# A six-layer decoder in one launch: five vector operations move to GpSimd, banded attention in one instruction per batch, the setup beside the first front layer

## The chip, the cores and the metric

The kernel runs on one core of a Trainium2 chip. The metric is the device time of one execution in microseconds, as the median of three runs: 1279.81 us before (1278.04 to 1280.41).

The engines are named as the profile names them: PE (TensorE), DVE (VectorE), ACT (ScalarE), POOL (GpSimd), and SP (SyncE, which issues transfers). Each works through its own instructions in their order and waits on semaphores.

## The reference, cut to what matters

Thirty-two sequences of 128 tokens of width 128 pass through six layers, each followed by a residual sum and a layer norm.

```
x = norm(x + scan_layer(x))        # W_in, causal convolution, silu, softplus delta, recurrence, gate, W_out
x = norm(x + banded_attention(x, ctx))   # 16 heads of width 8, window of 16 keys
x = norm(x + experts(x))           # 2 of 8 experts and a shared one
x = norm(x + self_attention(x))    # causal, one head
x = norm(x + cross_attention(x, ctx, mask))
x = norm(x + quantised_ffn(x))     # rmsnorm, rounding to 8 bits, ternary weights, gelu

# the recurrence, for each of 16 states n, over time t, for 256 channels:
#   h = h * exp(delta * A[n]) + delta * B[n] * u ;   y = y + h * C[n]
#   result (y + u * D) * silu(res) @ W_out
# the banded attention, for each head:
#   softmax over 16 earlier keys of (q . k) / sqrt(8), times v
```

## The kernel before, in words

The 32 sequences are worked in eight groups of four (`G`, `NB`), so a tile is 128 channels by 512 columns (four sequences of 128 tokens), or twice that for the two halves of the 256 inner channels. A group passes through seven layers of code: `front` (projection, convolution, delta), `scan` with `gates` (the recurrence and the silu gate), `keys` and `window` (banded attention and the gating of the experts), `experts` (experts and self-attention), and `cross` (cross-attention and the quantised network).

The groups are staggered. `run` calls `at_once` once for each stage: in a full stage the scan of group g+3 stands beside the front of g+4, the window of g+2, the experts of g+1 and the cross of g. There is one stage with the front alone, then eight with a scan (numbered 0 to 7 here; the three full ones from 4 to 6 are the passes of a hardware loop), then three without a scan: window, experts and cross; experts and cross; cross alone. Each layer is a generator per engine that yields between steps, and `together` merges them on each engine by the table `SLOTS`, which holds for every stage the place of each layer's steps. So `SLOTS` alone sets the order on each engine around the change.

A scan step n (lines 1204 to 1233) is on DVE a product `drive` (L1208), the scan itself (L1219, `state`) and a product `read` (L1232). POOL adds `read` to `y_sum` (L429), ACT makes the exponential `decay` of the next step (L895), and PE spreads B and C over the partitions into `b_ps` and `c_ps`. `read` and `decay` have two buffers, so that the read of step n waits for the sum of step n-2.

Between two groups DVE runs `start_group` (L1195 to L1201): a copy `bc_split`, the sum `delta` (L1199) and the product `du` (L1201), which the next drive needs. `window_layer` on DVE begins with the gate `y_sum * g_res` (L1242), which PE's W_out product waits for. For each of four sequences it then takes, in two halves of eight heads, a maximum (L1266) and a subtraction (L1268) from PSUM, one half for each score bank. ACT takes the exponential of each half (L947), PE turns it (L610), ACT copies it (L951), PE multiplies it with the values (L618), and DVE divides (L1253, L1255). POOL makes `k_heads` (L438) for each sequence.

`weigh` scales the self-attention's weights on DVE (L1179), and `cross` makes the sum `x5b` there (L1410), which is used only near the layer's end (L1434).

The setup stands ahead of everything. SP issues all 39 weight loads on one queue and after them the first `x_in`; all engines wait for all of them (`LOADED`). Then PE turns eight weight matrices (L454), multiplies for means (L461, L462) and turns the quantised weights (L469), while DVE makes the constants. Only then does the front of group 0 start (L484, convolution L493, `bc` L499, delta L507).

## Time and profile before

| what | before |
|---|---|
| median of three runs | 1279.81 us (1278.04 to 1280.41) |
| the profiled execution | 1277.91 us |
| its span, first to last instruction | 1276.4 us |
| mean granted clock of PE | 0.831 of full speed |
| busy: DVE, PE, ACT, POOL | 1065.7, 888.7, 809.9, 553.4 us |
| first scan starts | 71.5 us |
| last scan starts | 1058.4 us |

The span of the profiled execution is 1.5 us below its own time, and that time is 1.9 us below the median. Busy time of an engine is the union of its instructions, and an instruction that is held by another engine counts as busy while it is held, so a long duration of one that is otherwise short is a wait inside.

### The profile page before, as it was taken

How to read it: one execution, taken by the hardware profiler on the slowest of the kernel's cores; microseconds unless marked ns; L12 is line 12 of the kernel's file. 1: busy time of each engine (PE TensorE's matmuls, PEld its weight loads, DVE VectorE, ACT ScalarE, POOL GpSimd, SP SyncE). 2: the span in 40 equal slices, each digit the busy share in tenths (PEclk: the TensorE clock that was granted, in tenths of full speed). 3: DMA queues.
4: the chain of work that ended last, by engine and by line, in shares of the span. 5: the costliest groups of instructions: out<-in, count | busy, mean ns of one | idle time of the engine just before them, and what ended most of it. 6: DMA issues, size and time to landing. Idle time of an engine off the chain costs nothing. (4 is left out here: it accounts for less than half of the span.)

```text
span 1276.4 us, 15811 instructions
## 1 busy us (share of the span) xinstructions
PE 888.7 (70%) x5648; PEld 425.1 (33%) x5662; DVE 1065.7 (83%) x1505; ACT 809.9 (63%) x1174; POOL 553.4 (43%) x207
## 2 busy tenths in 40 slices
PE   0645378368947995689658984897487867887652
PEld 0311133123423443344323442343233333434241
DVE  2489999788999999999999999999999885555544
ACT  0255266356856797588849874878586764766633
POOL 3058677346633662456244825374527424200000
PEclk9967599578978997799869975999697867988985
DMA  6000000000000000000000000000000000000000
GB/s 149 8 8 1 8 9 2 0 9 9 1 1 8 12 2 0 25 12 1 1 25 10 0 0 16 18 0 0 0 17 12 1 0 9 12 1 11 8 9 9
DMA packets 29289, 13.56 MB, mean 11 GB/s; under 512 B 7512, under 2 KB 28848, under 8 KB 29232
## 3 DMA queue, kind: packets, MB, share of 16 engines
q1 hardware_dynamic: 21840, 10.52, 3.1%
q10 hardware_dynamic: 7392, 2.29, 0.7%
q8 instruction: 34, 0.56, 0.2%
q14 instruction: 23, 0.19, 0.1%
HBM read 10.71 MB, written 2.10 MB: 10 GB/s over the span
## 5 line engine op out<-in xcount | busy, mean ns | idle before, releaser
L429 POOL TENSOR_TENSOR y_sum<-y_sum,read 128x1024 f32<-128x1024 f32 x128 | 466.8, 3647 | 438.5 <-DVE read L1232 437.4
L1219 DVE TENSOR_TENSOR_SCAN state<-decay,drive 128x1024 f32<-128x1024 f32 x128 | 309.0, 2414 | 2.0 <-issue 1.0
L895 ACT ACTIVATE decay<-delta,a_neg 128x1016 f32<-128x1016 f32 x128 | 144.2, 1137 | 68.3 <-DVE state L1219 42.9
L1208 DVE TENSOR_TENSOR drive<-du,b_ps 128x1024 f32<-128x1024 f32 x128 | 155.6, 1215 | 10.5 <-PE b_ps L533 7.9
L816 ACT ACT_TABLE_LOAD x122 | 156.5, 1283 | 2.9 <-PEq L1460 0.8
L1232 DVE TENSOR_TENSOR read<-state,c_ps 128x1024 f32<-128x1024 f32 x128 | 155.3, 1213 | 0.7
L536 PE MATMUL c_ps<-bc_split,sel 96*128 96x512 bf16 x128 | 60.5, 472 | 119.8 <-DVE read L1232 119.6
L438 POOL TENSOR_TENSOR k_heads<-kT,head_mask 128x1280 f32<-128x1280 f32 x32 | 76.6, 2392 | 118.5 <-ACT kT L918 75.7
L687 PE MATMUL two_ps<-x,w_up 128*128 128x512 f32 x128 | 75.0, 669 | 15.9 <-DVE ak L1334 15.9
L536 PEld LDWEIGHTS c_ps<-bc_split,sel 96*128 96x128 bf16 x128 | 13.3, 104 | 187.3 <-DVE read L1232 160.3
L1334 DVE TENSOR_TENSOR ak<-aq,two_ps 128x512 f32<-128x512 f32 x64 | 43.3, 677 | 34.7 <-PE two_ps L692 34.6
L533 PE MATMUL b_ps<-bc_split,sel 96*128 96x512 bf16 x128 | 58.9, 460 | 16.7 <-DVE bc_split L1197 13.1
L982 ACT ACTIVATE aq<-two_ps,up_col 128x512 f32<-128x512 f32 x64 | 44.0, 687 | 39.3 <-PE two_ps L687 39.0
L601 PE MATMUL win_ps<-k_heads,qT 64*32 64x512 f32 x512 | 68.9, 608 | 0.0
L493 PE MATMUL last_ps<-xT,w_conv 128*128 128x512 f32 x128 | 60.9, 621 | 0.7 <-ACT xT L843 0.7
L689 PE MATMUL two_ps<-ak,w_down 128*128 128x512 f32 x112 | 60.2, 621 | 0.0
L1266 DVE TENSOR_REDUCE top<-win_ps 128x8 f32<-128x512 f32 x64 | 43.5, 679 | 17.9 <-PE win_ps L601 17.9
L610 PE MATMUL win_ps<-ident,probs 128*128 128x128 f32 x256 | 41.9, 299 | 23.7 <-ACT probs L947 23.5
L951 ACT ACTIVATE pT<-win_ps 128x512 f32<-128x512 f32 x64 | 37.6, 596 | 28.5 <-PE win_ps L610 27.9
L947 ACT ACTIVATE probs<-probs 128x512 f32<-128x512 f32 x64 | 38.0, 625 | 13.3 <-DVE probs L1268 13.0
L1268 DVE TENSOR_TENSOR probs<-win_ps,top 128x512 f32<-128x512 f32 x64 | 44.3, 692 | 2.2
L610 PEld LDWEIGHTS win_ps<-ident,probs 128*128 128x128 f32 x256 | 31.6, 151 | 41.3 <-ACT probs L947 34.3
(316 smaller groups left out, 1794.8 us busy)
## 6 DMA issues: line engine op xcount, KB each, us to landing
x_in<-in_x SPq DMA_DIRECT2D x8, 256.0 KB, 2.8
ctx_win<-in_ctx SPq DMA_DIRECT2D x8, 256.0 KB, 2.8
out_x<-out_tok SPq DMA_DIRECT2D x8, 256.0 KB, 2.2
ctx_tok<-in_ctx ACTq DMA_DIRECT2D x7, 256.0 KB, 2.9
last_tiles<-in_L_attn_conv_w SPq DMA_DIRECT2D x1, 512.0 KB
w_up<-in_L_ffn_up_w SPq DMA_DIRECT2D x1, 512.0 KB
w_down<-in_L_ffn_down_w SPq DMA_DIRECT2D x1, 512.0 KB
last_tiles<-in_L_ffn_w SPq DMA_DIRECT2D x2, 256.0 KB
```

The source lines that it names most:

```text
L429: pool.tensor_tensor(y_sum[:], y_sum[:], read[:, n % 2], ALU.add).then_inc(sem("y_sum"), 1)
L438: pool.tensor_tensor(k_heads[:], kT[:, b].unsqueeze(1).broadcast_to([P, PAIRS, PAD + L]), head_mask[:].unsqueeze(2).broadcast_to([P, PAIRS ...
L493: mm = pe.matmul(bank[:], w_conv[:, k, h * P:(h + 1) * P], xT[:, :, k:k + L], start=(k == 0), stop=(k == TAPS - 1))
L536: pe.matmul(c_ps[:], sel[:, NS + n], bc_split[:], start=True, stop=True).then_inc(sem("c_ps"), 1)
L601: mm = pe.matmul(win_ps[u][QB * c:QB * c + QB, :], qT[rows_u, b * L + QB * c:b * L + QB * c + QB], k_heads[rows_u, :, QB * c:QB * c + KW], ...
L610: mm = pe.transpose(win_ps[u][:, i * P:(i + 1) * P], probs[:, 2 * pair:2 * pair + 2].rearrange("p h k -> p (h k)"), ident[:])
L687: pe.matmul(two_ps[1][:], w_up[:, i - 1], x2[:], start=True, stop=True).then_inc(sem("up_ps"), 1)
L816: act.preload_act_table_set(name)
L895: act.activation(decay[:, n % 2, :, 1:], delta[:].rearrange("p h (b t) -> p (h b) t", b=NB)[:, :, 1:], ACT.Exp, scale=a_neg[:, n:n + 1]).t ...
L1208: dve.tensor_tensor(drive[:], du[:], b_ps[:].unsqueeze(1).broadcast_to(both), ALU.mult).then_inc(sem("drive"), 1)
L1219: dve.tensor_tensor_scan(state[:, n % 2].rearrange("p h t -> p (h t)"), decay[:, n % 2].rearrange("p s t -> p (s t)"), drive[:].rearrange( ...
L1232: dve.tensor_tensor(read[:, n % 2], state[:, n % 2], c_ps[:].unsqueeze(1).broadcast_to(both), ALU.mult).then_inc(sem("read"), 1)
```

## The change

Five operations go from DVE to POOL: `delta`, `du`, the gate, the scaling of `self_w`, and `x5b`. `bc_split` stays on DVE, as the last step of `front`. In the banded attention the two score banks become one tile `win_both`, and maximum, subtraction and exponential take all 16 heads of a sequence at once. Beyond these words the change also rebuilds the setup. The loads are split over the queues of SP and ACT into those of the front, of the preparation and late ones; the front of group 0 waits for the first sort alone; and the preparation of the other weights becomes a layer `prep` that is merged with the front of group 0. All tables of `SLOTS` are new.

```diff
 SLOTS = {
     "pool": {
-        "scan": (0, 2, 4, 5, 6, 8, 9, 11, 12, 13, 14, 15, 16, 17, 18, 19),
-        "window": (1, 3, 7, 10),
+        "window": (0, 3, 5, 12, 16),
+        "scan": (1, 2, 4, 6, 7, 8, 9, 13, 14, 15, 17, 18, 19, 21, 23, 26),
+        "cross": (10, 11),
+        "front": (20, 22),
+        "experts": (24, 25),
     },
...
-    at_once(front=front(0, first=True))
+    at_once(front=front(0, first=True), prep=prep())
...
-        win_ps = [ps(f"win_ps{i}", [P, T]) for i in range(2)]
+        win_both = ps("win_both", [P, 2, T])
+        win_ps = [win_both[:, i] for i in range(2)]
...
+        front_loads = [
+            (cw_row.rearrange("p c k -> p (c k)"), rows(conv_w.rearrange("c o k -> (c o k)"))),
+            (w_dt[:], W_dt.rearrange("(h p) n -> p h n", p=P)),
+        ]
+        front_loads_act = [
+            (w_xi, W_in[:, 0:DI]), (a_neg[:], rows(A_log)), (w_x[:], W_xproj.rearrange("(h p) n -> p h n", p=P)),
+            (cb_col[:], halves(conv_b)), (bdt_col[:], halves(b_dt)), (d_col[:], halves(D_param)),
+        ]
...
+            sp.dma_start(x_in[:], x_g[0]).then_inc(sem("x_in"), 16)
+            for dst, src in front_loads:
+                sp.dma_start(dst, src, allow_slow_non_contiguous=True).then_inc(sem("front_in"), 16)
...
@@ gpsimd @@
+            def front_layer(g, first=False, beside_cross=False):
+                pool.wait_ge(sem("sp_ln"), g + 1)
+                if not first:
+                    pool.wait_ge(sem("decay"), g * NS)
+                pool.tensor_tensor(delta[:], sp_abs[:], sp_relu[:], ALU.add).then_inc(sem("delta"), 1)
+                yield
+                pool.wait_ge(sem("delta"), g + 1)
+                if not first:
+                    pool.wait_ge(sem("drive"), g * NS)
+                pool.tensor_tensor(du[:], delta[:], xi[:], ALU.mult).then_inc(sem("du"), 1)
...
             def window_layer(g, first=False):
+                pool.wait_ge(sem("y_sum"), g * NS + NS)
+                pool.wait_ge(sem("g_res"), g * HALVES + HALVES)
+                pool.tensor_tensor(y_sum[:], y_sum[:], g_res[:], ALU.mult).then_inc(sem("y_gated"), 1)
...
+            def experts_layer(g, first=False):
+                pool.wait_ge(sem("self_step"), g * 3 + 3)
+                pool.tensor_tensor(self_w[:], self_w[:], self_sum[:].unsqueeze(2).broadcast_to([P, NB, L]), ALU.mult
+                                   ).then_inc(sem("self_w"), 1)
...
+            def cross_layer(g, first=False, last=False, beside_gates=True, beside_front=True):
+                pool.wait_ge(sem("x5"), g + 1)
+                pool.tensor_tensor(x5b, x5, b2_row[:].unsqueeze(1).broadcast_to([P, NB, D]), ALU.add).then_inc(sem("x5b"), 1)
...
@@ tensor @@
                 def turn(b, u):
-                    pe.wait_ge(sem("probs"), g * (2 * NB) + 2 * b + u + 1)
+                    pe.wait_ge(sem("probs"), g * NB + b + 1)
...
@@ scalar @@
+            for dst, src in front_loads_act:
+                act.dma_start(dst, src, allow_slow_non_contiguous=True).then_inc(sem("front_in"), 16)
+            for dst, src in prep_loads_act:
+                act.dma_start(dst, src, allow_slow_non_contiguous=True).then_inc(sem("weights_in"), 16)
...
-                    for u in range(2):
-                        yield
-                        table(EXP_LN)
-                        act.wait_ge(sem("xs_shift"), g * (2 * NB) + 2 * b + u + 1)
-                        p = probs[:, u * PAIRS:(u + 1) * PAIRS]
-                        act.activation(p, p, ACT.Exp, scale=float(HD) ** -0.5).then_inc(sem("probs"), 1)
+                    yield
+                    table(EXP_LN)
+                    act.wait_ge(sem("xs_shift"), g * NB + b + 1)
+                    act.activation(probs[:], probs[:], ACT.Exp, scale=float(HD) ** -0.5).then_inc(sem("probs"), 1)
...
@@ vector @@
-                    for u in range(2):
...
+                    s = win_both[:].rearrange("p u (h k) -> p (u h) k", k=KW)
+                    dve.wait_ge(sem("xs_ps"), g * (2 * NB) + 2 * b + 2)
+                    dve.tensor_reduce(top[:], s, X, ALU.max).then_inc(sem("xs_top"), 1)
+                    dve.wait_ge(sem("xs_top"), g * NB + b + 1)
+                    dve.tensor_tensor(probs[:], s, top[:].unsqueeze(2).broadcast_to([P, HEADS, KW]), ALU.subtract
+                                      ).then_inc(sem("xs_shift"), 1)
```

How the order moves at three places. The first is PE in the setup, where the work on the first group begins. Before:

```order
L462 MATMUL win_ps<-out_bias,mean_w 128x3
L469 MATMUL win_ps<-ident_b,w_q 128x128 x4
L469 MATMUL two_ps<-ident_b,w_q 128x128 x4
L484 MATMUL last_ps<-ident,x_in 128x128 x4
L493 MATMUL last_ps<-xT,w_conv 128x512 x8
L499 MATMUL last_ps<-xi,w_x 96x512 x2
L507 MATMUL last_ps<-xi,w_dt 128x512 x4
```

Now, from PE's first product on:

```order
L539 MATMUL last_ps<-ident,x_in 128x128 x4
L550 MATMUL last_ps<-xT,w_conv 128x512 x8
L556 MATMUL last_ps<-xi,w_x 96x512 x2
L507 MATMUL win_both<-ident,last_tiles 128x128 x2
L507 MATMUL two_ps<-ident,last_tiles 128x128
```

The transposes of `x_in` (L484, now L539) and the convolution (L493, now L550) moved ahead of the turning of the weights (L507, then L510 to L517), which now stands between the `bc` product (L556) and the delta product (L564).

The second is DVE where one scan ends and the next begins (stages 2 and 3, written out ahead of the loop). Before:

```order
L1232 TENSOR_TENSOR read<-state,c_ps 128x1024
L1348 SCALAR_TENSOR_TENSOR resid_two<-two_ps,out_bias,x 128x512
L1197 COPY bc_split<-bc_next 96x512
L1199 TENSOR_TENSOR delta<-sp_abs,sp_relu 128x1024
L1201 TENSOR_TENSOR du<-delta,xi 128x1024
L1160 TENSOR_TENSOR x<-resid_two,squares_two 128x512
L1242 TENSOR_TENSOR y_sum<-y_sum,g_res 128x1024
L1208 TENSOR_TENSOR drive<-du,b_ps 128x1024
L1219 SCALAR_TENSOR_TENSOR state<-decay,drive 128x1024
```

Now:

```order
L1301 TENSOR_TENSOR read<-state,c_ps 128x1024
L1270 COPY bc_split<-bc_next 96x512
L1411 SCALAR_TENSOR_TENSOR resid_two<-two_ps,out_bias,x 128x512
L1381 TENSOR_TENSOR attT<-win_both,comb_split 96x512
L1384 CAST qT<-attT 96x512
L1387 TENSOR_TENSOR att<-attT,qT 96x512
L1244 TENSOR_TENSOR x<-resid_two,squares_two 128x512
L1277 TENSOR_TENSOR drive<-du,b_ps 128x1024
L1288 SCALAR_TENSOR_TENSOR state<-decay,drive 128x1024
```

`delta`, `du` and the gate are gone from between the last `read` and the next `drive`, and the splitting of the experts' weights (`attT`, `qT`, `att`) has come in there.

The third is POOL at the end of scan 0. Before:

```order
L429 TENSOR_TENSOR y_sum<-y_sum,read 128x1024 x17
L438 TENSOR_TENSOR k_heads<-kT,head_mask 128x1280
L429 TENSOR_TENSOR y_sum<-y_sum,read 128x1024
L438 TENSOR_TENSOR k_heads<-kT,head_mask 128x1280
L429 TENSOR_TENSOR y_sum<-y_sum,read 128x1024 x3
```

Now:

```order
L463 TENSOR_TENSOR y_sum<-y_sum,read 128x1024 x13
L447 TENSOR_TENSOR delta<-sp_abs,sp_relu 128x1024
L463 TENSOR_TENSOR y_sum<-y_sum,read 128x1024
L452 TENSOR_TENSOR du<-delta,xi 128x1024
L463 TENSOR_TENSOR y_sum<-y_sum,read 128x1024 x2
L468 TENSOR_TENSOR y_sum<-y_sum,g_res 128x1024
```

`delta` stands behind the thirteenth sum of the scan, `du` behind the fourteenth, and the gate behind the sixteenth, ahead of the next group's sums.

## Rows read from the trace of the kernel before

**Rows 1.** page, part 1: busy time, share of the span and instructions of each engine

```profile
PE 888.7 (70%) x5648; PEld 425.1 (33%) x5662; DVE 1065.7 (83%) x1505; ACT 809.9 (63%) x1174; POOL 553.4 (43%) x207
```

**Rows 2.** busy time by stretch: stretch, length, then PE, PEld, DVE, ACT, POOL

```profile
659.10:793.27 134.17, 104.96 (x703) 51.68 (x704) 128.41 (x180) 100.84 (x146) 66.06 (x20) 0.86 0.03 8
...
1061.00:1124.00 63.00, 55.65 (x460) 27.77 (x460) 28.34 (x70) 40.79 (x63) 13.52 (x6) 0.87 0.04 10
```

**Rows 3.** timeline of the start, all engines: start, length, engine, line, operation, idle before

```profile
18.94 0.98 SPq L325 DMA_DIRECT2D last_tiles<-in_L_ffn_w  x2
...
25.34 0.23 DVE L1091 CAST ident_b<-ident 128x128 bf16<-128x128 f32 x1 [25.34 <-DMA last_tiles<-in_L_ffn_w]
...
28.13 2.17 DVE L1097 TENSOR_TENSOR w_conv<-last_tiles 128x256 f32<-128x256 f32 x4
...
31.99 0.66 PE L454 MATMUL win_ps<-ident,last_tiles 128*128 128x128 f32 x2 [31.99 <-DVE a_neg L1104]
...
35.46 0.57 PE L462 MATMUL win_ps<-out_bias,mean_w 128*128 128x3 f32 x2
...
44.81 1.11 PE L484 MATMUL last_ps<-ident,x_in 128*128 128x128 f32 x4 [4.57 <-DVE w_t L1140]
...
46.68 8.69 PE L493 MATMUL last_ps<-xT,w_conv 128*128 128x512 f32 x16 [0.75 <-ACT xT L843]
...
70.22 1.22 DVE L1208 TENSOR_TENSOR drive<-du,b_ps 128x1024 f32<-128x1024 f32 x1
```

**Rows 4.** timeline of DVE in one pass of the loop: four of the five operations

```profile
793.47 1.21 DVE L1199 TENSOR_TENSOR delta<-sp_abs,sp_relu 128x1024 f32<-128x1024 f32 x1
...
794.72 1.23 DVE L1201 TENSOR_TENSOR du<-delta,xi 128x1024 f32<-128x1024 f32 x1
...
797.01 1.23 DVE L1242 TENSOR_TENSOR y_sum<-y_sum,g_res 128x1024 f32<-128x1024 f32 x1
...
836.53 0.69 DVE L1410 TENSOR_TENSOR last_tiles<-last_tiles,b_row 128x512 f32<-128x512 f32 x1
```

**Rows 5.** the same timeline and, last, ScalarE's decay from the page's groups

```profile
824.36 0.68 DVE L1266 TENSOR_REDUCE top<-win_ps 128x8 f32<-128x512 f32 x1
...
827.01 1.21 DVE L1208 TENSOR_TENSOR drive<-du,b_ps 128x1024 f32<-128x1024 f32 x1
...
L895 ACT ACTIVATE decay<-delta,a_neg 128x1016 f32<-128x1016 f32 x128 | 144.2, 1137 | 68.3 <-DVE state L1219 42.9
```

**Rows 6.** lines L429 and L1219 (min/median/max), then POOL's and DVE's timeline around 818

```profile
L429 POOL TENSOR_TENSOR y_sum<-y_sum,read x128: 2342/4272/4304, 76.2 to 1063.0; 128x1024 f32<-128x1024 f32 x128
...
L1219 DVE TENSOR_TENSOR_SCAN state<-decay,drive x128: 2272/2284/4376, 71.5 to 1058.4; 128x1024 f32<-128x1024 f32 x128
...
818.46 2.35 POOL L429 TENSOR_TENSOR y_sum<-y_sum,read 128x1024 f32<-128x1024 f32 x1
...
818.68 4.28 DVE L1219 TENSOR_TENSOR_SCAN state<-decay,drive 128x1024 f32<-128x1024 f32 x1
```

**Rows 7.** timeline of DVE at the end of the first scan

```profile
137.60 2.28 DVE L1219 TENSOR_TENSOR_SCAN state<-decay,drive 128x1024 f32<-128x1024 f32 x1
...
147.93 3.26 DVE L1201 TENSOR_TENSOR du<-delta,xi 128x1024 f32<-128x1024 f32 x1
```

**Rows 8.** timelines after the last scan: POOL, DVE, then all engines

```profile
1058.60 6.77 POOL L429 TENSOR_TENSOR y_sum<-y_sum,read 128x1024 f32<-128x1024 f32 x2 [0.32 <-DVE read L1232]
...
1069.92 1.22 DVE L1242 TENSOR_TENSOR y_sum<-y_sum,g_res 128x1024 f32<-128x1024 f32 x1
...
1100.19 0.69 DVE L1266 TENSOR_REDUCE top<-win_ps 128x8 f32<-128x512 f32 x1 [0.46 <-PE win_ps L601]
...
1101.52 0.68 DVE L1266 TENSOR_REDUCE top<-win_ps 128x8 f32<-128x512 f32 x1
...
1102.96 0.63 ACT L947 ACTIVATE probs<-probs 128x512 f32<-128x512 f32 x1 [0.70 <-DVE probs L1268]
...
1105.81 0.29 DVE L1255 TENSOR_TENSOR att<-win_ps,norm 128x128 f32<-128x128 f32 x1
```

More of the change, by code:

```diff
@@ L62 @@
[L62 to L68 removed]
+        "cross": (0, 7, 16, 20, 21, 22, 33, 56, 63, 72, 73, 75, 76, 77, 80, 81, 83, 85, 89, 90, 92, 93, 97),
@@ L69 @@
+        "scan": (1, 2, 3, 9, 10, 24, 26, 30, 37, 38, 42, 47, 54, 55, 64, 71, 86),
+        "experts": (4, 14, 18, 23, 29, 32, 35, 40, 45, 60, 62, 84, 87, 88, 91, 94, 96, 99),
+        "window": (5, 8, 17, 19, 25, 27, 28, 31, 36, 39, 41, 44, 49, 50, 51, 57, 65, 67, 69, 74, 78, 79, 82, 95, 98, 100),
+        "gates": (6, 12, 13),
+        "keys": (11, 15),
+        "front": (34, 43, 46, 48, 58, 59, 61, 66, 70),
+        "prep": (52, 53, 68),
     },
     "dve": {
-        "window": (0, 9, 18, 19, 25, 30, 32, 33, 39, 42, 43, 44, 49, 50, 55, 56, 68, 74, 77, 79, 81, 82, 86, 88, 90),
@@ L77 @@
+        "cross": (10, 13, 20, 26, 38, 39, 64, 71, 74, 77, 78, 83, 88, 105, 108),
+        "window": (11, 22, 30, 36, 37, 48, 53, 54, 58, 66, 68, 75, 81, 85, 86, 87, 92, 107, 109, 110),
+        "experts": (14, 21, 24, 31, 35, 40, 47, 52, 62, 69, 90, 97, 106, 111),
+        "prep": (16, 91, 93, 94, 95, 96, 98, 99, 100, 103, 104),
+        "front": (59, 61, 63, 102),
     },
@@ L88, in together, with unused, run @@
         assert more == (left[name] > 0), name
-def unused(g, **where):
+def unused(*group, **where):
     return iter(())
-def run(engine, slots, front, scan, gates, keys, window, experts, cross, begin=lambda: None):
+def run(engine, slots, front, scan, gates, keys, window, experts, cross, prep, finish=lambda: None):
     def at_once(**layers):
-        begin()
         together(slots, layers)
-    at_once(front=front(0, first=True))
+        finish()
+    at_once(front=front(0, first=True), prep=prep())
     at_once(scan=scan(0, first=True), gates=gates(0, first=True), front=front(1))
@@ L1229, in scan_layer @@
                     dve.wait_ge(sem("state"), g * NS + n + 1)
[L1230 removed]
+                    if n >= 2 or not first:
                         dve.wait_ge(sem("y_sum"), g * NS + n - 1)
```

379 lines of the change are left out of this document (193 added, 186 removed).

## The prediction

> **What bounds the kernel now.** I read the busy times first, then the stretches stage by stage, then for each stage the timeline of the engine that has no time left. Over the whole span DVE is busy 83% and no other engine above 70% [rows 1], but three parts have different limits. In a pass of the loop DVE works 128.41 of 134.17 us [rows 2]: there DVE sets the pace, and what leaves DVE shortens the pass. The first 70 us hold no scan at all. All engines wait until 25.34 us for the last load, then the weights are prepared until 44.81, and only then does the front of group 0 run, to the first drive at 70.22 [rows 3]. The last 215 us, from 1061 to 1276.4, hold no scan either; in their first 63 us DVE works 28.34 and PE 55.65 [rows 2], so there the length of the chain from engine to engine counts and DVE's sum does not.
>
> **The setup.** This part of the change is not in its short description, and I expect about half the gain from it. Issuing a load costs the queue 0.49 us (two in 0.98), and the last one lands 25.34 - 19.92 = 5.4 us after its issue [rows 3]. After the change the front of group 0 waits for `x_in` and eight loads: three transfers on SP's queue and six on ACT's. Six issues are 2.9 us, landing 5.4 later: some 9 us with the start. Then the four products for the convolution's weights (2.17 us, the row at 28.13) and two small copies: the convolution can start at about 11.5 instead of 46.68. ACT's own 17 issues end at 17 x 0.49 = 8.3 us and hold up nothing that is ready earlier. From the convolution to the first drive it takes 70.22 - 46.68 = 23.5 us today. Now PE turns the weights between the `bc` and the delta product, 36.03 - 31.99 = 4.0 us [rows 3], and `delta` and `du` run on POOL, 2.35 each like its sums of as many elements [rows 6], against 1.21 and 1.23, with handoffs 2.5 more. That makes 11.5 + 23.5 + 4.0 + 2.5 = 41.5. DVE's preparation, from 36.03 to 44.81, now falls into times in which DVE waits for the front, but some of it stands ahead of the first drive, so I add 1.5 and take a first drive at 43: **-27 us**. Bounds: -30 if nothing of it shows, -11 if the front's loads share the transfer engines with the other 30 and land as late as today, near 25 us.
>
> **A full stage on DVE.** The five operations are 1.21, 1.23, 1.23 and 0.69 us [rows 4], and `self_w`, of the same 512 elements as `x5b`, I count at 0.69 too. The next instruction starts some 0.05 before the end of one, so they take 4.8 us of DVE's time: 1.2 each for `delta`, `du` and the gate, 0.6 each for `self_w` and `x5b`. Maximum and subtraction of a sequence take 827.01 - 824.36 = 2.65 us as four instructions of 512 elements. Two of 1024 are not in the trace; the drive, which reads PSUM too, takes 1.21 for 1024 [rows 5]. Two of them are 2.4, so 0.25 is saved per sequence and 1.0 per stage. Bounds: nothing, if a maximum over two banks costs as much as two over one, and 1.2. A full stage thus loses 5.8 us. Stages 3 to 6 are full in this sense: 23.2. Stage 1 has no experts and no cross (`delta`, `du`, gate, merging): 4.6; stage 2 no cross: 5.2; stage 7 has no next scan to prepare: 3.4. That sums to 36.4.
>
> **What it costs again: POOL in the way of the scan.** A sum on POOL has a median of 4.27 us, but a minimum of 2.34; a scan has a median of 2.28 and a maximum of 4.38. The two rows at 818 show why: the sum begins at 818.46 and takes 2.35, and the scan that begins 0.22 later takes 4.28 [rows 6]. Whichever begins second is held until the first is done. Mostly it is POOL, since the scan follows its `read` at once on DVE while POOL must be told; then nothing is lost. But where two POOL operations stand back to back, the second is there first, and the scan loses 2.0 us. That happens once in a pass today. POOL now gets 3 x 2.35 and, at half the elements, 2 x 1.2, or 9.5 us more per pass, and `delta` and `du` stand directly behind a sum. Against that, between their places DVE has much that does not collide (maximum over 2048 elements, drive, the gating), and a pass has 134 us for some 100 of scans, sums and head products. I take one more held scan in three of the seven stages 1 to 7, +6. Bounds: none more and today's gone as well, or one for each moved operation; both are rivals below. The Trainium skill ("SBUF — State Buffer", section "SBUF: two separate sides") states this as an exclusive lock: DVE instructions with two SBUF inputs, or in a two-port mode, share a port pair with GpSimd, and whichever starts first keeps it for its whole instruction. By that rule each of the five operations is a chance to hold a scan, and if each did, the time would be that of the slower rival below; on the form of the wait the trace agrees (4.28 against 2.28).
>
> Stage 0 I cost at nothing. There scan and sum fill the time alone: 2.28 for the scan and 2.34 for the sum [rows 6, 7], in turn, 4.6 us a step. `delta` and `du` find no gap, hold one scan each for 2.3, and so cost +4.6; DVE loses their 2.4 and the 2.0 that today's `du` is itself held by a sum (3.26 against 1.23) [rows 4, 7]. Bounds: -4.4 and +5. **Stages 0 to 7: -36.4 + 6 = -30 us.**
>
> **The three stages without a scan.** The chain counts here. The gate runs at 1069.92 to 1071.14, behind a layer norm's product in DVE's order, though the sums end at 1058.60 + 6.77 = 1065.37 [rows 8]. On POOL it can end at 1065.4 + 2.35 = 1067.7, 3.4 earlier; PE has work of other layers ahead of W_out, so I take -2. In the banded attention the halves overlap today: the first maximum begins at 1100.19, the second at 1101.52, the second exponential at 1102.96, and the sequence is done at 1106.1 [rows 8]. With both banks in one instruction the maximum waits for the second score, 1.3 us later; two instructions of 1.2 then end at 1103.9 instead of 1102.9 (1101.52 + 2 x 0.69), the exponential takes about 1.14 like a decay of 1016 elements [rows 5] instead of 0.63 and ends at 1105.1 instead of 1103.6, and the first half is no longer turned ahead of the second: 1.8 us per sequence, four sequences, +7. `self_w` takes 1.2 on POOL instead of 0.69, twice on the chain, +1.2 with handoffs. `x5b` leaves DVE's way to the rounding, -0.6. The new order of experts against window in the first of these stages can move some 4 us either way, and I count it as nothing. **Tail: +6 us**, bounds -4 and +12. In the stages with a scan the same 1.8 us are hidden behind scan steps on DVE; that cover is gone where PE waits for the exponential with a product for `b_ps` or `c_ps` queued behind it, and then DVE would wait for its next drive or read.
>
> **The sum.** -27 - 30 + 6 = -51: 1277.9 - 51 = 1226.9 for a profiled execution. The median of the runs lies 1.9 above the profiled one, which gives **1229 us**.
>
> **The rivals.**
> - *DVE no longer sets the pace.* DVE saves its 5.8 us and waits as long again, behind PE (held by the merged exponential) or behind held scans. Against it: PE is busy 104.96 and ACT 100.84 of 134.17 [rows 2], so neither is full. For it: all orders are new, and every engine waits in order. The stages then gain nothing: 1277.9 - 27 + 6 + 1.9 = 1259. Chance 0.15.
> - *The front's loads come late.* The large weights behind them take their share of the transfers. The setup saves 11 instead of 27: 1245. Chance 0.07.
> - *No held scans at all.* The new order avoids today's 2.0 per pass too: -36.4 - 14 instead of -30, near 1209. Chance 0.08.
> - *Slower: each moved operation holds a scan, and the sum pushed behind it holds the next.* In a full stage that costs 3 x (2.35 + 2.0) + 2 x 1.2 = 15.5 against 5.8 saved, +9.7 in seven stages, +68: 1277.9 + 68 - 27 + 6 + 1.9 = 1327. It decides from 8.8 us of holds in a stage, between four and five scans held where one is today. For it speaks the rows at 818; against it, that 128 sums run beside 128 scans today and all but a few wait without harm. Chance 0.04.
> - That the change does not do what it says: a part that stays serial in the setup would show as the second rival, and I give it nothing of its own.
>
> **How the numbers follow.** The forecast has 0.66. The range 1208 to 1258 reaches from the case without held scans nearly to that of no gain in the stages, and holds the late loads; outside lie about half of each of the outer two, the slower case and small remainders, 0.2 together. All cases but the slower one end more than 0.2% (2.6 us, about what a measurement of this kernel can tell from none) below today: faster 0.95, same 0.01, slower 0.04.
>
> **What would show it.** The first drive near 43 us, not 70; passes of the loop near 129 us; DVE without L1199, L1201, L1242, L1179 and L1410, with 32 maxima of about 1.2 us instead of 64 of 0.68; scans of 4.3 us at most twice in a pass; the last scan's end to the end of the span near 222 us. Wrong would be: passes still at 134 with idle time on DVE, a first drive after 50, or many long scans.

## The result, and the profile after

The changed kernel takes 1273.53 us, the median of 8 runs (1254.81 to 1275.65), against 1279.82 before (1278.04 to 1281.0). The ratio is 0.989 with a 95% interval of 0.9845 to 0.9935. The ratio is that of the faster runs alone, four of the eight with a mean of 1265.7 us, because the other four lie more than 1.5% above the fastest and count as slow. By the medians it is a gain of 6.3 us, by the ratio one of 14, where 50 were forecast; both lie above the stated range of 1208 to 1258. The profiled execution took 1271.63 us, its span 1269.9.

Split at the first drive and at the end of the last scan, as the prediction did it (before, and the forecast, stand beside it):

| part | before | forecast | after | change |
|---|---|---|---|---|
| start to the first drive | 70.2 | -27 | 44.4 | -25.9 |
| first drive to the last scan's end | 990.5 | -30 | 991.7 | +1.2 |
| last scan's end to the end | 215.7 | +6 | 233.9 | +18.2 |

The page of the changed kernel begins with the busy times, which answer to [rows 1]:

```profile
PE 914.6 (72%) x5648; PEld 438.6 (35%) x5662; DVE 1029.2 (81%) x1401; ACT 805.1 (63%) x1141; POOL 647.6 (51%) x247
```

DVE has 36.5 us less to do than before, and the kernel got 6 faster. POOL has 94 more, and PE, of which no product was added, is busy 26 us longer. The timeline of its start, the row of the convolution and, from DVE's timeline, that of the first drive [rows 3]:

```profile
13.13 8.98 PE L550 MATMUL last_ps<-xT,w_conv 128*128 128x512 f32 x16 [7.49 <-ACT xT L909]
...
44.37 1.22 DVE L1277 TENSOR_TENSOR drive<-du,b_ps 128x1024 f32<-128x1024 f32 x1
```

So the setup did what was forecast. Busy time by stretch, in the columns of [rows 2] and behind them PE's granted clock, the transfers' share and GB/s: one pass of the loop, stage 7, and the three stages without a scan:

```profile
643.51:780.21 136.70, 108.33 (x704) 52.24 (x705) 124.20 (x170) 100.58 (x143) 78.02 (x25) 0.86 0.03 8
915.92:1036.02 120.10, 92.00 (x619) 43.27 (x619) 110.77 (x132) 83.42 (x116) 67.72 (x20) 0.81 0.02 7
1036.02:1269.90 233.88, 159.97 (x925) 86.48 (x929) 108.51 (x290) 126.33 (x214) 20.86 (x12) 0.77 0.03 8
```

Here a pass is cut from drive to drive, not as in [rows 2]. Cut like this, the same pass took 135.4 us before, with 129.7 of them busy on DVE. So DVE works 5.5 us less than before, and the pass is 1.3 us longer. The waits of DVE in that pass (engine, line waited for: us in total, times, longest), first the longest one for PE before, then the four now:

```profile
DVE lg_top L1283 <- PE win_ps L662: 0.8, 1, 0.8
```

```profile
DVE ak L1394 <- PE two_ps L749: 2.9, 2, 2.4
DVE top L1326 <- PE win_both L658: 2.1, 2, 1.5
DVE lg_top L1343 <- PE win_both L719: 2.0, 1, 2.0
DVE drive L1277 <- PE b_ps L590: 1.8, 2, 1.3
```

DVE waits for PE, at four kinds of places. As a mean of the three passes these waits for PE are 8.2 us a pass, where they were 0.7 before. In the same pass, two instructions of DVE are held by POOL for more than a microsecond; the timelines of POOL and of DVE show the first:

```profile
664.17 2.32 POOL L475 TENSOR_TENSOR k_heads<-kT,head_mask 128x1280 f32<-128x1280 f32 x1 [5.53 <-ACT kT L985]
```

```profile
664.20 2.84 DVE L1253 TENSOR_TENSOR last_tiles<-last_tiles,cross_top 128x512 f32<-128x512 f32 x1
...
682.01 3.68 DVE L1288 TENSOR_TENSOR_SCAN state<-decay,drive 128x1024 f32<-128x1024 f32 x1 [0.54 <-issue]
```

The subtraction of 0.69 us begins 0.03 behind `k_heads` and ends 0.55 behind its end; the scan of 2.28 lies beside a sum. That is 2.15 + 1.40 = 3.6 us of holds in this pass; before it was 2.0 at the scan of [rows 6] and 1.7 at the same subtraction. So the holds did not grow. The idle time did.

### The profile page after: what moved, and what is told of

It is laid out like the page before. It is cut to its first block, busy times and chain, and to the rows that moved or that the text cites. A ratio compares the mean times of both kernels' runs of the same rounds, so it can differ in the third digit from the quotient of the medians.

```text
span 1269.9 us, 15757 instructions
## 1 busy us (share of the span) xinstructions
PE 914.6 (72%) x5648; PEld 438.6 (35%) x5662; DVE 1029.2 (81%) x1401; ACT 805.1 (63%) x1141; POOL 647.6 (51%) x247
## 4 chain that ended last, share of the span: by engine, by line
PE 40%; DVE 29%; ACT 15%; issue 11%; POOL 2%; ACTq 1%; DVEq 0%; another core or an unknown queue 0%; POOLq 0%
DVE state L1288 8%; DVE read L1301 5%; PE win_both L658 4%; PE last_ps L550 4%; PE two_ps L744 3%; ACT decay L962 3%; PE two_ps L746 3%; DVE drive L1277 2%; ACT L873 2%; PE win_both L649 2%; POOL y_sum L463 2%; PE win_both L667 2%; PE win_both L627 2%; PE last_ps L564 1%; DVE top L1326 1%
## 5 line engine op out<-in xcount | busy, mean ns | idle before, releaser
L463 POOL TENSOR_TENSOR y_sum<-y_sum,read 128x1024 f32<-128x1024 f32 x128 | 483.9, 3781 | 226.3 <-DVE read L1301 224.5
L1288 DVE TENSOR_TENSOR_SCAN state<-decay,drive 128x1024 f32<-128x1024 f32 x128 | 313.5, 2449 | 3.2 <-issue 2.6
L667 PE MATMUL win_both<-ident,probs 128*128 128x128 f32 x256 | 42.8, 314 | 54.4 <-ACT probs L1012 54.4
L481 POOL TENSOR_TENSOR self_w<-self_w,self_sum 128x512 f32<-128x512 f32 x8 | 8.3, 1040 | 140.5 <-DVE self_sum L1408 140.5
L590 PE MATMUL b_ps<-bc_split,sel 96*128 96x512 bf16 x128 | 58.4, 456 | 18.4 <-DVE bc_split L1270 11.5
L658 PE MATMUL win_both<-k_heads,qT 64*32 64x512 f32 x512 | 69.7, 615 | 0.0
L550 PE MATMUL last_ps<-xT,w_conv 128*128 128x512 f32 x128 | 61.9, 629 | 8.3 <-ACT xT L909 7.7
L1047 ACT ACTIVATE aq<-two_ps,up_col 128x512 f32<-128x512 f32 x64 | 44.0, 687 | 36.5 <-PE two_ps L744 35.9
L746 PE MATMUL two_ps<-ak,w_down 128*128 128x512 f32 x112 | 66.5, 680 | 0.0
L667 PEld LDWEIGHTS win_both<-ident,probs 128*128 128x128 f32 x256 | 33.5, 160 | 74.1 <-ACT probs L1012 69.4
L487 POOL TENSOR_TENSOR last_tiles<-last_tiles,b_row 128x512 f32<-128x512 f32 x8 | 10.2, 1274 | 94.8 <-DVE last_tiles L1433 94.8
L1326 DVE TENSOR_REDUCE top<-win_both 128x16 f32<-128x1024 f32 x32 | 38.9, 1217 | 13.7 <-PE win_both L658 13.5
L1016 ACT ACTIVATE pT<-win_both 128x512 f32<-128x512 f32 x64 | 36.6, 592 | 17.1 <-PE win_both L667 16.0
```

Of the source, the lines that this page charges most:

```text
L463: pool.tensor_tensor(y_sum[:], y_sum[:], read[:, n % 2], ALU.add).then_inc(sem("y_sum"), 1)
L550: mm = pe.matmul(bank[:], w_conv[:, k, h * P:(h + 1) * P], xT[:, :, k:k + L], start=(k == 0), stop=(k == TAPS - 1))
L658: mm = pe.matmul(win_ps[u][QB * c:QB * c + QB, :], qT[rows_u, b * L + QB * c:b * L + QB * c + QB], k_heads[rows_u, :, QB * c:QB * c + KW], ...
L667: mm = pe.transpose(win_ps[u][:, i * P:(i + 1) * P], probs[:, 2 * pair:2 * pair + 2].rearrange("p h k -> p (h k)"), ident[:])
L746: pe.matmul(two_ps[0][:], w_down[:, i - 2], hid_w[:], start=False, stop=False)
L1288: dve.tensor_tensor_scan(state[:, n % 2].rearrange("p h t -> p (h t)"), decay[:, n % 2].rearrange("p s t -> p (s t)"), drive[:].rearrange( ...
```

## The experiments

The kernels put the parts of the change together anew. Two orders are told apart: the *old* one, the tables of places of the kernel before, and the *new* one, those of the change. The old tables have no places on POOL for the five operations; they got there the places among the sums that the change gives them, and a merged step got the place of the second half. Other places were not tried. All have the new setup. The theories: A, the new order makes DVE wait; B, DVE no longer sets the pace, and what leaves it comes back as waiting; C, the moved operations end later or hold scans; D, the merged instructions hold PE; E, the new order gives the moved operations room and pays for it with DVE waiting for PE; F, the granted clock of PE is what makes a stretch long or short. The table puts the results together; a pass is the mean of stages 4 to 6, read as the distance from drive to drive, DVE's idle time is the pass less its busy time, and the last column runs from the first drive of stage 7 to the end.

| order, on POOL, heads | median us | pass | DVE busy + idle | stage 7 and tail |
|---|---|---|---|---|
| before the change | 1279.8 | 134.6 | 129.7 + 4.9 | 344.1 |
| old, none, halves | 1251.4 | 134.6 | 129.7 + 4.9 | 343.8 |
| old, `delta` and `du`, halves | 1281.1 | 139.2 | 131.4 + 7.8 | 346.7 |
| old, gate, `self_w`, `x5b`, halves | 1286.2 | 137.7 | 127.6 + 10.1 | 349.5 |
| old, gate, `x5b`, halves | 1273.6 | 136.5 | 130.0 + 6.5 | 347.8 |
| old, all five, halves | 1310.3 | 141.6 | 129.0 + 12.6 | 352.2 |
| old, none, merged | 1285.2 | 136.5 | 128.9 + 7.6 | 361.6 |
| old, all five, merged | 1327.6 | 143.2 | 128.2 + 15.0 | 364.4 |
| new, `delta` and `du`, halves | 1277.9 | 137.9 | 127.9 + 10.1 | 352.1 |
| new, `delta` and `du`, merged | 1271.5 | 137.7 | 127.2 + 10.6 | 344.9 |
| new, all five, halves | 1257.9 | 134.3 | 126.6 + 7.7 | 341.4 |
| new, all five, merged (the change) | 1273.5 | 135.7 | 124.0 + 11.7 | 354.0 |
| new, all five, merged but for the last group | 1254.6 | 135.7 | 124.0 + 11.7 | 342.1 |

Busy and idle time, passes and tails are those of one profiled execution each. How far they can differ for one kernel, the repeats show: the change has medians of 1273.5, 1269.0 and 1271.1 us, and 354.0, 350.6 and 344.9 in the last column; the new setup alone has medians of 1251.4 and 1255.9, and 343.8 in both.

**The setup alone.** The kernel before with the change's loads and `prep`:

```diff
-    at_once(front=front(0, first=True))
+    at_once(front=front(0, first=True), prep=prep())
```

> The kernel before with the new setup alone: before's order of steps, all five operations on DVE, heads in two halves. All theories: first drive near 44 us instead of 70.22, and the stages as before (990 us together) and the tail too (216), so about 1279.8 - 26 = 1254 us. If it lands above 1265, the early start costs something later that the profile of the changed kernel hides in its stages.

1251.39 us, ratio 0.9812 (0.9762 to 0.9862). The first drive came at 43.06, and the tail was as before. The new setup thus brings 28 us by these medians (24 by a second run of it, below), and the rest of the change takes 22 of them back.

**The five operations, the old order.** For the loop and the stages around it, on DVE and on POOL:

```diff
-                dve.tensor_tensor(delta[:], sp_abs[:], sp_relu[:], ALU.add).then_inc(sem("delta"), 1)
+                pool.tensor_tensor(delta[:], sp_abs[:], sp_relu[:], ALU.add).then_inc(sem("delta"), 1)
...
-                dve.tensor_tensor(y_sum[:], y_sum[:], g_res[:], ALU.mult).then_inc(sem("y_gated"), 1)
+                pool.tensor_tensor(y_sum[:], y_sum[:], g_res[:], ALU.mult).then_inc(sem("y_gated"), 1)
```

> As the run with the new setup alone, and the five operations on GpSimd; before's order otherwise, heads in two halves. Theory A (the new order of steps makes DVE wait for TensorE): in the old order the 4.8 us that leave DVE are gained in a pass, 134.2 to about 130, in all some 25 less than the setup alone, near 1230. Theory B (DVE is no longer what sets the pace; whatever leaves it comes back as waiting): passes within 1 us of 134, about 1254. Theory C (the moved operations end later or hold scans): passes of 136 or more, 1265 and up.

1310.34 us, slower than before at a ratio of 1.0245 (1.0221 to 1.027). Theory C, far above the 1265 that it gave as its least: 59 us above the setup alone. Three runs took the five apart. The first has on POOL, beside sums and `k_heads`, the layer of `delta` and `du` alone:

```diff
-            run(pool, SLOTS["pool"], front_layer, scan_layer, unused, unused, window_layer, experts_layer, cross_layer, unused)
+            run(pool, SLOTS["pool"], front_layer, scan_layer, unused, unused, window_layer, unused, unused, unused)
```

> New setup, old order, halves; of the five operations only delta and du on GpSimd. In the run with all five there the two scans beside delta and du took 4.2 us each and the last sum ended 10 us after its read. If these two alone cause its 59 us: about 1251 + 45 to 59, 1296 to 1310, passes of 139 to 142. If the gate and the scaling cause it: under 1265.

1281.05 us: `delta` and `du` alone cost 30, half of the 59. The timeline of POOL in this run at the end of a scan, and DVE's beside it:

```profile
908.60 2.34 POOL L442 TENSOR_TENSOR delta<-sp_abs,sp_relu 128x1024 f32<-128x1024 f32 x1
...
915.20 2.34 POOL L447 TENSOR_TENSOR du<-delta,xi 128x1024 f32<-128x1024 f32 x1
```

```profile
908.87 4.22 DVE L1274 TENSOR_TENSOR_SCAN state<-decay,drive 128x1024 f32<-128x1024 f32 x1
...
915.48 4.22 DVE L1274 TENSOR_TENSOR_SCAN state<-decay,drive 128x1024 f32<-128x1024 f32 x1
...
928.21 0.69 DVE L1230 TENSOR_TENSOR x<-resid_two,squares_two 128x512 f32<-128x512 f32 x1 [2.83 <-ACT squares_two L883]
```

Each of the two begins 0.3 us ahead of a scan and holds it for 1.94. That is 3.9 us of holds against 2.4 saved, and DVE then waits 2.83 for ACT's squares, where in the setup alone it waits 0.4.

The second has the other three there:

```diff
-            run(pool, SLOTS["pool"], front_layer, scan_layer, unused, unused, window_layer, experts_layer, cross_layer, unused)
+            run(pool, SLOTS["pool"], unused, scan_layer, unused, unused, window_layer, experts_layer, cross_layer, unused)
```

> New setup, old order, halves; gate, scaling of the self-attention's weights and the sum ahead of the quantised network on GpSimd, delta and du on DVE. If delta and du caused the loss: 2.5 us leave DVE in a pass and no scan is held more than today, so 1251 - 5 x 2.5 = 1238 at best, to 1251 if they turn into waiting. If the gate or the scaling is late on GpSimd: 1258 and up, DVE waiting for the layer norms' x or TensorE's two_ps.

1286.19 us. In its passes no scan is held more than before, and they are still 3.1 longer, though DVE has 2.1 less to do. One wait stands out; the timeline of all engines there:

```profile
780.82 4.26 POOL L448 TENSOR_TENSOR y_sum<-y_sum,read 128x1024 f32<-128x1024 f32 x1 [0.41 <-DVE read L1298]
785.05 1.03 POOL L466 TENSOR_TENSOR self_w<-self_w,self_sum 128x512 f32<-128x512 f32 x1
...
790.05 0.75 DVE L1412 SCALAR_TENSOR_TENSOR resid_two<-two_ps,out_bias,x 128x512 f32<-128x512 f32 x1 [3.44 <-PE two_ps L769]
```

The scaling of `self_w` stands behind a sum that is itself held by a scan. PE's product and DVE's residual are late by 3.44 us, five times the 0.69 that DVE was spared.

The third leaves the scaling on DVE as well:

```diff
-            run(pool, SLOTS["pool"], unused, scan_layer, unused, unused, window_layer, experts_layer, cross_layer, unused)
+            run(pool, SLOTS["pool"], unused, scan_layer, unused, unused, window_layer, unused, cross_layer, unused)
```

> New setup, old order, halves; only the gate and the sum ahead of the quantised network on GpSimd, the scaling of the self-attention's weights and delta and du on DVE. In the run with the three, DVE waited 3.4 us a pass for TensorE's two_ps, which uses the scaled weights. If the scaling behind the last sums was the cause of its 35 us: DVE saves 1.8 a pass and waits for nothing new, 1242 to 1254. If the gate is late as well: passes of 136 and more, 1262 and up.

1273.60 us, so the scaling was not all: without it, gate and `x5b` still cost 1.9 us a pass. The timelines of POOL and DVE:

```profile
781.03 2.37 POOL L452 TENSOR_TENSOR y_sum<-y_sum,g_res 128x1024 f32<-128x1024 f32 x1 [0.17 <-POOL y_sum L447]
```

```profile
780.58 3.17 DVE L1430 TENSOR_SCALAR out_tok<-last_tiles,mv,rs 128x128 f32<-128x128 f32 x4
```

Four small instructions that take 1.15 us together in the run with `delta` and `du` alone take 3.17 beside the gate. The 1.9 us that leave DVE come back as 2.02 on instructions that are no scan. The rest is waiting: for PE, DVE waits 2.7 us a pass, 0.7 in the setup alone, and half of the 2.7 at its drives (`b_ps`).

**The merged heads, the old order.**

```diff
-                    for u in range(2):
...
+                    dve.tensor_reduce(top[:], s, X, ALU.max).then_inc(sem("xs_top"), 1)
```

> As the run with the new setup alone, and maximum, subtraction and exponential over all 16 heads; before's order, the five operations on DVE. Theory A: 0.25 us less for each of 4 sequences, a pass 1 us shorter, the tail up to 7 longer, 1248 to 1258. Theory B: passes as before, 1254 to 1261. Theory D (the merged instructions hold TensorE, which turns the exponentials later, and that is what ate the gain): passes 2 to 6 us longer, DVE waiting for TensorE's b_ps or two_ps, 1270 and up.

1285.18 us, 34 above the setup alone. Theory D: the passes grow by 1.9 and the tail by 13. The stretch from the first sequence's division to the last residual, by stretch, of the setup alone and then of this run:

```profile
1068.61:1110.51 41.90, 36.79 (x365) 16.00 (x364) 21.21 (x49) 28.24 (x43) 4.65 (x2) 0.92 0.01 1
```

```profile
1091.12:1145.12 54.00, 42.81 (x365) 20.04 (x364) 20.43 (x43) 27.72 (x40) 4.64 (x2) 0.75 0.00 1
```

The same 365 products; 12.1 us more, of which PE's busy time is 6.0, at a granted clock that fell from 0.92 to 0.75. The other 6.1 are time in which PE stands idle, 11.2 us instead of 5.1. In the passes DVE now waits 1.8 us behind the scores, at the maximum, where it waited 0.2.

**All of it in the old order.** The tables of places alone are put back:

```diff
-        "scan": (1, 2, 4, 6, 7, 8, 9, 13, 14, 15, 17, 18, 19, 21, 23, 26),
+        "scan": (0, 2, 4, 5, 6, 8, 9, 11, 12, 13, 14, 15, 16, 17, 18, 19),
```

> The changed kernel in the order of steps of the kernel before: new setup, five operations on GpSimd, merged heads, but the tables of places of before. Theory A: the whole gain of the stages shows, passes near 129, about 1225 to 1235. Theory B: within 5 us of the setup alone, 1250 to 1260. Theories C and D: slower than the setup alone, 1262 and up, like the changed kernel's 1254.8 to 1275.7.

1327.60 us, ratio 1.0374 (1.0356 to 1.0391). Theory A falls: the new order does not spoil the change, it saves it. In the old order its parts cost 76 us, and the new order wins 54 of them back. Two of DVE's waits show where: with all five on POOL and halves, the old order has 3.44 us a pass behind `self_w` and 2.99 behind ACT's squares, and in the new one neither is left.

**Parts taken out in the new order.** The heads in halves again:

```diff
+                    for u in range(2):
+                        heads = slice(u * PAIRS, (u + 1) * PAIRS)
...
+                        dve.tensor_reduce(top[:, heads], s, X, ALU.max).then_inc(sem("xs_top"), 1)
```

> The changed kernel with the heads again in two halves, each half in the place of the merged step; its order, setup and the five operations on GpSimd stay. Theory D (the merged instructions delay TensorE, and pay for it in passes and tail): the passes lose what they lost in the old order, 2 us each, and the tail 13, so 15 to 30 us faster than the changed kernel's 1273.5, near 1245 to 1258. Rival (in the order that was made for them the merged instructions save DVE their 0.25 a sequence and cost nothing): within 5 us of 1273.5 or slower, passes 1 us longer.

1257.88 us, ratio 0.9833 (0.9792 to 0.9874), 15.6 below the changed kernel's first median. Its tail was 220.2 instead of 233.9; its stages with a scan took 993.4 instead of 991.7. So in eight stages the merging earns 1.7 us, which is less than profiles of one kernel differ, and it costs 13.7 in the tail against the first profile, 5.2 against the repeat with the shortest. In a pass it does two things. DVE waits for PE 8.2 us with merged heads and 4.2 with halves, and one scan is held, for 1.4 us, where with halves it is two or three, for 3.6 to 5.4.

Then, with the heads merged, the gate, the scaling and `x5b` back on DVE; and after it the same with halves:

```diff
-                pool.tensor_tensor(y_sum[:], y_sum[:], g_res[:], ALU.mult).then_inc(sem("y_gated"), 1)
...
-            run(pool, SLOTS["pool"], front_layer, scan_layer, unused, unused, window_layer, experts_layer, cross_layer, unused)
+            run(pool, SLOTS["pool"], front_layer, scan_layer, unused, unused, window_layer, unused, unused, unused)
...
+                dve.tensor_tensor(y_sum[:], y_sum[:], g_res[:], ALU.mult).then_inc(sem("y_gated"), 1)
```

> The changed kernel with the gate, the scaling of the self-attention's weights and the sum ahead of the quantised network back on DVE, the gate ahead of the first drive as in the kernel before; delta and du stay on GpSimd. Theory B (DVE does not set the pace in the new order, so its 2.5 us more a pass fall into idle time): passes within 1 us of 136, total within 6 of 1273.5. Theory of my prediction (DVE's sum sets the pass): passes 2.5 longer, about 1273.5 + 15 = 1289. Theory C (these three are late on GpSimd): 5 to 15 faster than 1273.5.

1271.53 us. The passes are 2.0 longer, near the 2.5 that DVE took back: in the new order these three do shorten a pass. But the stage with the first window took 112.6 us instead of 119.4, and the tail 227.1 instead of 233.9, and that undoes it. The tail is no proof, as the unchanged kernel's own lies between 225.4 and 233.9; its stage with the first window lies within 119.1 and 119.5.

> The new order with halves and with only delta and du on GpSimd; gate, scaling and the sum back on DVE, the gate ahead of the first drive. It separates the new order from what stands in it: the same content in the old order took 1281. Theory E (the new order's worth is that delta, du and the scaling find room on GpSimd, and it costs DVE some 6 us of waiting for TensorE in a pass): 1255 to 1268, passes 136 to 139. If the new order were better for any content: under 1250.

1277.89 us. The passes came as theory E said (137.9), the total did not. The new order is not good for any content: with `delta` and `du` alone DVE is idle 10.1 us in a pass, twice as long as in the kernel before, and the total is only 3 us below that of the same content in the old order.

**PE's clock.** Products of `bc_split` that nobody reads, ahead of the waits for the merged exponentials of the last group:

```diff
+                    if u == 0 and isinstance(g, int) and g == G - 1:
+                        fill(4)
```

> The changed kernel with four products whose result nobody reads on TensorE ahead of the wait for each merged exponential, in the first stage without a scan alone. Theory F (of the merging's 14 us in the tail about half is the longer chain and the rest TensorE at the lower granted clock, since it now stands idle 2 us at each sequence): the granted clock in that stretch rises from 0.85 to 0.95, the tail falls from 233.9 to 222 to 228, total 6 to 12 below the changed kernel. Rival (the chain alone): clock or not, the tail stays within 2 us or grows.

The same stretch, from the first sequence's division to the last residual, of the changed kernel and then of this run:

```profile
1076.72:1123.62 46.90, 38.06 (x361) 16.86 (x363) 20.58 (x42) 26.42 (x41) 5.88 (x3) 0.85 0.01 1
```

```profile
1077.51:1119.81 42.30, 35.35 (x375) 15.50 (x375) 20.55 (x41) 25.60 (x40) 5.88 (x3) 1.00 0.01 1
```

With 14 more products on record PE is busy 2.7 us less, and the stretch is 4.6 shorter, at a clock of 1.00 instead of 0.85. But in the two repeats of the unchanged kernel (below) the stretch took 45.5 us at a clock of 0.89 and 43.5 at 0.96. So its length does go with the clock, as theory F says; that the products raised it is shown only as far as 1.00 lies above 0.85, 0.89 and 0.96. With halves the stretch takes 41.3 us at 0.96: at the same clock the merging costs it 2.2. In the total, 1265.72 us, the products' gain is not clear of the noise: the changed kernel run again gave 1269.04. The same products at four waits of the last stage, on the setup alone:

```diff
+                if last:
+                    fill(8)
                 pe.wait_ge(sem("ri"), g + 1)
```

> The run with the new setup alone, with products that nobody reads on TensorE ahead of four long waits of the last stage (1.9, 3.6, 6.7 and 7.3 us), where the granted clock was 0.60 and TensorE busy 18.9 of 51.8 us. Theory F: the last stage falls by 3 to 7 us, total 1244 to 1248. Rival (the chain there is not TensorE's): 1251 or up to 2 more.

1258.38 us. The last stage took 51.6 us against 51.8, though its clock rose from 0.60 to 0.66: theory F fails there. But the profile differs from that of the setup alone at a place where the code is the same. Stage 1, of the setup alone and then of this run:

```profile
125.20:240.90 115.70, 73.20 (x540) 31.48 (x540) 104.32 (x102) 59.71 (x81) 68.42 (x20) 0.75 0.01 3
```

```profile
128.30:253.40 125.10, 81.51 (x540) 33.99 (x540) 105.67 (x102) 59.62 (x81) 66.89 (x20) 0.69 0.01 3
```

Two runs put such products ahead of that stage, into a bank of `two_ps` that is free there (the lines of the second are the last two):

```diff
                         spread_c(g, (n + 1) % NS)
+                    if first:
+                        fill(4)
+                    elif isinstance(g, int) and g == 1:
+                        fill(2)
```

> The run with the new setup alone, with four products that nobody reads on TensorE after each spreading of C in stage 0, where TensorE was busy 37 of 82 us at a granted clock of 0.62. Theory F (the clock that stage 0 leaves behind sets the length of stage 1): granted clock above 0.8 in stages 0 and 1, stage 1 at 106 to 112 us instead of 115.7 or 125.1, total 1243 to 1248 with a spread under 5. Rival (stage 1 varies for another reason, a transfer or DVE's order): stage 1 at 115 to 125 whatever the clock, total 1250 to 1263; if the products delay b_ps, stage 0 grows above 83.

1262.06 us, with stage 0 at 86.8 us, its clock at 0.72, and stage 1 at 124.9 with 0.68: theory F fails again, though the clock rose less than it asked for. The clock of stage 0 is not what sets stage 1: after the same 0.62 in stage 0, stage 1 took 115.7 us in the setup alone and 125.1 in the run before this one.

> As the run with the products in stage 0, with two more after each spreading of C in stage 1. Theory F: the clock stays near 1 through stage 1, another 0 to 3 us less there, 1241 to 1247. Rival: the products stand in TensorE's order ahead of work that DVE waits for, stage 1 grows by 2 or more.

1257.18 us (1254.25 to 1259.94). Stage 1 took 114.9 us at 0.79, and the four runs lie within 5.7 us, but the products cost 4.7 us in stage 0, so nothing is won.

**The merging in the tail alone.** The last group's heads in halves, all others merged:

```diff
+                    if isinstance(g, int) and g == G - 1:
+                        for u in range(2):
...
+                    else:
```

> The changed kernel with the heads in two halves for the last group alone, whose window stands in the first stage without a scan. If the merging is paid for in the tail: stages as in the changed kernel (first drive 44, last scan's end 1036), tail 220 to 222 instead of 230 to 234, total 9 to 14 below the changed kernel run beside it, and a spread under 6 us. If its price lies in the stages with a scan: within 3 us of the changed kernel.

> The changed kernel unchanged, on the same chip: 1264 to 1276 again, stages with a scan as in its two earlier profiles within 0.3 us, the tail between 228 and 235 with the granted clock.

1254.56 us, ratio 0.9806 (0.9766 to 0.9847), against 1271.10 for the changed kernel on the same chip. The stages with a scan took 991.9 us, as in the changed kernel, and the tail 222.0. So the merging's price is in the tail: 16.5 us by the medians, 11.5 by the two ratios (the other is 0.9896, 0.9851 to 0.9941). In the profile of the kernel beside it, against what was expected, the tail was 225.4, stages 2 to 4 were 6 us longer than in the first profile, and stage 6 was 4 shorter. Between profiles the price is thus anything from 3.4 us, against this one, to 11.9, against the first.

The changed kernel had been run once more before that:

> The changed kernel once more, unchanged. If the clock is what varies, its runs lie between 1254 and 1276 again, the longer ones at the lower mean clock, and the profiled one differs from the first profile (stage 1 of 119.4 us at 0.73, stages 4 to 6 of 134.7 to 136.7, tail 233.9 at 0.77) in those stages where its granted clock differs.

1269.04 us (1263.68 to 1276.48). All stages with a scan agree with the first profile within 0.1 us; the tail was 230.5 at 0.81 instead of 233.9 at 0.77. Between these two it is the tail that varies, and the clock with it.

> The new setup alone again, on the same chip: median 1250 to 1256, at least 10 us below the changed kernel beside it; runs above 1258 are those whose stage 1 took some 125 us instead of 115.7.

The setup alone, at last, gave 1255.85 us, ratio 0.9812 (0.9782 to 0.9842), 15 below the changed kernel beside it. Its profiled execution had stage 1 at 124.8. The setup alone, the change with the last group in halves and the change with all groups in halves are the best of these kernels; they can't be told apart.

## Why the prediction was wrong, point by point

**The setup** was right: -25.9 for -27. The convolution began at 13.1 instead of 11.5, and the rest of the chain took 31.2 us where 31.5 were estimated.

**A full stage** is the step that failed: "a full stage thus loses 5.8 us". DVE's own work did fall by 129.7 - 124.0 = 5.7, but a pass grew by 1.1, since DVE's idle time rose from 4.9 to 11.7. The sentence behind that step, that in a pass "what leaves DVE shortens the pass", took DVE's 128.41 of 134.17 us as proof that nothing else was near. The waits show that PE was: DVE waits for it 8.2 us a pass instead of 0.7. Its sign of being wrong, passes still at 134 with idle time on DVE, is what came. Of the other stages, 1 and 2 were forecast 4.6 and 5.2 us shorter and became 3.9 and 4.5 longer; stage 7 became 8.3 shorter where 3.4 were forecast, so that the sum of the stages hides misses both ways.

The table shows that each part, alone and in the old order, makes a pass longer by 1.9 to 4.6 us. The rows are known: a scan held twice by `delta` and `du`, `resid_two` late by 3.44 behind `self_w`, `out_tok` held by the gate, the maximum waiting 1.8 for the scores with merged heads. The first rival, at 0.15, had the outcome (no gain in the stages) and in part the cause: it named a wait behind PE, held by the merged exponential. With halves in the same order DVE waits for PE 4.2 us a pass instead of 8.2, so the merging has a part of some 4 us in it, and most of the rest comes with the new order. Its time of 1259 missed by the tail.

**The holds** came out in number and not in size. The prediction took one more held scan in three of the seven stages, +6. In stages 1, 2 and 3 there is one more each, but all that scans were held in stages 1 to 7 came to 17.1 us after 16.6 before, as many of the holds are shorter. That the number was met is luck: with the same places on POOL the old order has two more held scans in each pass, and with halves in the new order there are two or three in each. The Trainium skill ("Perfetto Trace Analysis", section "Optimizing Scalar/DVE Operations") says of GpSimd and DVE that, since they share a port into SBUF, moving work from one to the other may not help. The trace agrees: 4.8 us of DVE's work moved in the old order made a pass 7.0 longer, with 3.8 us more of held scans in it.

**Stage 0** was right at nothing (82.0 to 81.4), and its two scans were held as forecast, for 4.0 us together.

**The tail** was mis-sized: +18.2 for +6. Stage 7 and the tail together, 344.1 before, were 341.4 with halves and 354.0 merged. So gate, scaling and order brought -2.7 there, and the merging, which the sum had at 7, cost 12.6 in this profile; with the tails of the two repeats it is 9.3 and 3.5. Of its mechanism one half was right: PE stands idle longer behind the longer chain from score to exponential, 6.1 us for four sequences in the run with the merging alone, 7 estimated, but only 2.1 in the new order at the same clock. Left out was the other half, that PE's products then run at a lower granted clock: 6.0 us more of busy time in that run, and in the changed kernel the stretch lies between 43.5 us at 0.96 and 46.9 at 0.85. The unread products agree with it, with 42.3 at 1.00. The same page and section of the Trainium skill says that, where an engine is not saturated but leaves others idle, breaking up its instructions may let work be completed sooner. That is this tail read backwards: DVE is busy 20.6 of 46.9 us there.

Open is which places of the new order make DVE wait for PE. Of the four kinds, `lg_top` stands at 2.0 us a pass in every kernel with the new order, merged or not, and so belongs to the order; `ak` and `top` fall from 2.9 and 1.2 us a pass to 0.8 and 0.1 with halves. None was moved by itself. Whether `delta` and `du` could go back to DVE in the new order was not tried.

## What to carry to other kernels

That an engine is busy 95% of a loop does not show that every operation taken off it shortens the loop; before an operation is moved, look at what its new engine has queued ahead of it, and at what stands beside it on the old one, in the rows around its new place. Measure a change that comes with new tables of order part by part, in both orders: here the new setup brought all of the gain. In a stretch where no engine is full, as in this tail, larger instructions lengthened the chain, and PE, idle longer, then ran at a lower granted clock. Run a kernel's profile more than once before a difference in one stretch is read: this tail differed by 8.5 us with nothing changed.

## What the runs showed of the hardware

- POOL holds not only scans. Four TENSOR_SCALAR instructions of DVE from SBUF to SBUF took 3.17 us beside a product on POOL and 1.15 without it, and a subtraction 2.84 instead of 0.69.
- Maximum and subtraction over two PSUM banks took 1.22 us each, as estimated from the drive; the exponential of 1024 elements 1.06.
- Code that is the same, instruction for instruction, took 115.7 or 125.1 us in stage 1, at a granted clock of 0.75 and 0.69, with PE busy 73.2 us in one and 81.5 in the other. The stage began at 125.2 us in the one and at 128.3 in the other; whether that or something else decides it is not shown. It is 9 of the 12 us by which two executions of the setup alone differ.
- Beside work that nobody reads a stretch of PE was 1.2 to 4.6 us shorter in one place; in another 51.6 us stood against 51.8, though the granted clock rose from 0.60 to 0.66; in a third it cost 4.7. A low granted clock did not set the length everywhere.
